# A state-space scan with four units a tile multiplied by B on TensorE instead of three, and eleven ring buffers instead of seven

### What does this kernel compute?

```python
xz = einsum(xn, in_proj_w); x_in, z = split(xz)
u = silu(causal_conv4(x_in) + conv_b)
dt_r, B, C = split(einsum(u, x_proj_w))
dt = softplus(einsum(dt_r, dt_proj_w) + dt_proj_b)
def step(h, inp):
    dA = exp(dt_t[:, :, None] * A)
    h = h * dA + (dt_t * u_t)[:, :, None] * B_t[:, None, :]
    y = einsum('bdn,bn->bd', h, C_t)
y = (ys + u * D_param) * silu(z)
return x + gate * einsum(y, out_proj_w)
```

### What was edited?

The ring has eleven buffers; four of them lie where w_out was, and w_out goes where w_inz was. The turned units are 1, 3, 5 and 7 of each tile instead of 1, 4 and 6. Z products stand in tiles 1 to 3, the folds of the gate into w_out in tiles 4 to 7, and w_out is loaded once all Z products are made. The decay of unit 1 of tile 0 is made before two copies, that of unit 1 of the later tiles in its own turn rather than at the end of the tile before. Two of the four diagonal matrices are made ahead of the loop.

```diff
--- before.py
+++ after.py
@@ -33,10 +33,10 @@
     UN = N // NU
     NG = 8
     GN = N // NG
-    WR = 7
+    WR = 11
     SLOTS = 2
     DTS = 3
-    TURNED = (1, 4, 6)
+    TURNED = (1, 3, 5, 7)
     ON_DVE = tuple(k for k in range(UN) if k not in TURNED)
     ND, NP_ = len(ON_DVE), len(TURNED)
     LAG = 3
@@ -116,7 +116,7 @@
 
         eqT, v_sb, y_sb = tiled(place("wk", TD), DT), tiled(place("wq", TD), TT), tiled(place("wv", TD), TT)
         ek, sT, xh, xmT = tiled(place("xn", TD), TT), tiled(place("ekT", TD), DT), tiled(place("q", TD), TT), tiled(place("xnT", TD), DT)
-        w_out = tiled(place("w_emb", CT * D), CT)
+        w_out = tiled(place("w_inz", CT * D), CT)
         w_dt = place("w_emb", DI, CT * D)[0:R]
         W2 = CT * D + DI
         w_xp = tiled(place("w_emb", CT * XP, W2), CT)
@@ -136,7 +136,8 @@
         b_diag = [place("w_ada", TT * NU * P, ND * NU * T + p * TT * NU * P).rearrange("p (b n t) -> p b n t", b=TT, n=NU) for p in range(NP_)]
         uy = tiled(place("xn", CT * T), CT)
         work = [tiled(a, NU) for a in [place("w_gate", NU * T, w * NU * T) for w in range(5)]
-                + [place("w_emb", NU * T, W2 + 2 * T + w * NU * T) for w in range(2)]]
+                + [place("w_emb", NU * T, W2 + 2 * T + w * NU * T) for w in range(2)]
+                + [place("w_emb", NU * T, w * NU * T) for w in range(4)]]
         assert len(work) == WR
         yT_sb, dtu_sb = place("bq", T), place("bv", T)
         dt, xd = tiled(place("ekT", DTS * T), DTS), place("att", T)
@@ -180,7 +181,7 @@
 
 
         FIRST = ["P", "D1", "T0", "Z0", "Z1"]
-        LONG = [[], ["Z2"], ["Z3"], ["Z4", "Z5"], ["Z6", "Z7"], ["A0", "A1"], ["A2", "A3"], ["M2", "M3"]]
+        LONG = [[], ["Z2", "Z3"], ["Z4", "Z5"], ["Z6", "Z7"], [], ["A0", "A1"], ["A2", "A3"], ["M2", "M3"]]
         Y_AT, T_AT, D_AT, LAST_O = 4, 6, 7, ["B0", "B1"]
 
         def short(c):
@@ -239,8 +240,9 @@
         EVACUATE_Z_AT, ADD_O_AT = (4, 6), (3, 5)
         EVACUATE_Y_AT = 4
         FINISH_AT, GATE_Y_AT = [6] * (CT - 2) + [5], [7] * (CT - 2) + [5]
-        FOLDS = {(1, 1): [0], (2, 1): [1], (3, 1): [2], (4, 1): [3], (5, 1): [4], (5, 5): [5], (6, 1): [6], (6, 5): [7]}
+        FOLDS = {(4, 2): [0], (4, 4): [1], (4, 5): [2], (4, 7): [3], (5, 5): [4], (6, 1): [5], (6, 5): [6], (7, 1): [7]}
         COPY_DTU_AT = 4
+        DIAGONALS_AT = (0, 1)
         LATE_O_AT = (6, 7)
 
         LAST = CT * UN - 1
@@ -295,11 +297,12 @@
             later = ON_DVE[1:]
             urgent = [("C", 0), ("B", later[0]), ("B", later[1]), ("C", 1), ("C", 2)]
             others = [pg for i, k in enumerate(later[2:]) for pg in (("B", k), ("C", 3 + i))]
-            for part, g in urgent + others + [("C", g) for g in range(1 + len(later), NG)] + [("B", 0)]:
+            for part, g in urgent + others + [("C", g) for g in range(1 + len(later), NG - 1)] + [("B", 0), ("C", NG - 1)]:
                 bc, to, first, s = (b_bc, ON_DVE.index(g), 0, b_in) if part == "B" else (c_bc, g, N, c_in)
                 sp_.dma_start(bc[:, to * GN:(to + 1) * GN, :],
                               bc_rows[:, (first + g * GN) * T:(first + (g + 1) * GN) * T].to_broadcast([P, GN * T])).then_inc(s[g], 16)
-            sp_.wait_ge(S["in_mm"], CT)
+            for j in range(CT):
+                sp_.wait_ge(*is_filled(f"Z{j}"))
             sp_.dma_start(w_out, by_rows(d["w_out"], CT)).then_inc(S["wout_in"], 16)
 
 
@@ -730,19 +733,18 @@
                         if u < SLOTS or not on_dve(u - SLOTS):
                             act.activation(decay_of[:, :, 0:1], zeros[:, :].rearrange("p (n a) -> p n a", a=1), ACT.Identity)
                         decays(u, decay_of, S["a_ready"])
-                    elif k != TURNED[0]:
+                    elif u != TURNED[0]:
                         decay_of_turned(u)
                     if u == 0:
                         evacuate("T0", dtuT[:, 0, :])
+                        decay_of_turned(TURNED[0])
                         act.wait_ge(S["gate_mm"], 1)
                         act.activation(gate_bc, gate_bank, ACT.Identity).then_inc(S["gate_sb"], 1)
                         act.wait_ge(S["gate_sb"], 1)
                         spread_dtu(0)
-                        decay_of_turned(TURNED[0])
                     if k == UN - 1 and c < CT - 1:
                         spread_dtu(c + 1)
                         evacuate(f"T{c + 1}", dtuT[:, (c + 1) % 2, :])
-                        decay_of_turned((c + 1) * UN + TURNED[0])
                     if u in FIRST_Z_AT:
                         j = FIRST_Z_AT.index(u)
                         evacuate(f"Z{j}", sz[:, j, :])
@@ -974,8 +976,8 @@
                     if c == 0 and k < UN - 2:
                         coming = u if on_dve(u) else made
                     else:
-                        coming = next_on_dve(u) if on_dve(u) else next_on_dve(next_on_dve(u))
-                    while u and made < min(coming, LAST) and next_on_dve(made) // UN <= (u + 1) // UN:
+                        coming = next_on_dve(u)
+                    while u and made < coming <= LAST and next_on_dve(made) // UN <= (u + 1) // UN:
                         made = next_on_dve(made)
                         times_b(made)
                     flat = lambda a: a.rearrange("p n t -> p (n t)")
@@ -1069,6 +1071,7 @@
 
             pool.wait_ge(S["dtu_copied"], 1)
             diagonals(0)
+            diagonals(1)
 
             def add_dt(c):
                 pool.wait_ge(*is_evacuated(f"D{c}"))
@@ -1097,9 +1100,8 @@
                         pool.wait_ge(c_in[k * NU // GN], 16)
                     if u < LAST:
                         pool.tensor_tensor(work[u % WR], work[u % WR], c_bc[:, NU * k:NU * (k + 1), :], ALU.mult).then_inc(S["hc_done"], 1)
-                    if u == 0:
-                        for p in range(1, NP_):
-                            diagonals(p)
+                    if u in DIAGONALS_AT:
+                        diagonals(2 + DIAGONALS_AT.index(u))
                     for o in FOLDS.get((c, k), ()):
                         if o == 0:
                             pool.wait_ge(S["gate_sb"], 1)
```

### What does the profiler show before the change?

The page is one execution under the profiler, slowest core; times in us unless marked ns, Lnnn a source line. Parts: engine busy times, 40 slices in busy tenths (PEclk is TensorE's granted clock), DMA queues, the critical chain, the costliest instruction groups (busy, mean ns, idle before and its releaser), DMA issues.

```text
span 362.1 us, 4443 instructions; the slowest of 8 cores (355.7 to 362.1 us)
## 1 busy us (share of the span) xinstructions
PE 302.2 (83%) x1614; PEld 225.0 (62%) x1614; DVE 305.3 (84%) x314; ACT 190.3 (53%) x356; POOL 234.6 (65%) x136
## 2 busy tenths in 40 slices
PE   6999689695989969873977977997979979959796
PEld 2888469542778415372766776675757656758652
DVE  5769876699659946796989999799999899999966
ACT  3633683650235325668545759755689365454400
POOL 2294622295100003976789999989999899999650
PEclk9999969999999967999699898999998999998999
DMA  8995997930000008998000000000000000000003
GB/s 200 314 311 202 324 338 262 268 161 0 2 0 3 0 7 190 210 272 314 2 2 0 0 2 0 3 0 0 3 0 0 2 0 2 0 2 0 2 1 116
DMA packets 6199, 31.80 MB, mean 88 GB/s; under 512 B 705, under 2 KB 833, under 8 KB 4130
## 3 DMA queue, kind: packets, MB, share of 16 engines
q1 hardware_dynamic: 6032, 31.39, 28.8%
q10 hardware_dynamic: 146, 0.13, 0.1%
HBM read 30.40 MB, written 1.11 MB: 87 GB/s over the span
## 4 chain that ended last, share of the span: by engine, by line
PE 42%; DVE 31%; DMA 14%; issue 7%; ACT 3%; SPq 2%; POOL 0%; DVEq 0%
DVE arena L992 15%; PE bankA L523 11%; PE bankB L538 7%; DMA arena<-bc_d 7%; DMA w_inx<-in_w_inx 6%; DVE arena L913 5%; PE bankB L457 5%; PE bankB L372 4%; DVE arena L939 3%; DVE arena L792 3%; PE bankB L510 2%; SPq L300 2%; PE bankA L331 2%; PE bankB L361 2%; PE bankB L454 1%
## 5 line engine op out<-in xcount | busy, mean ns | idle before, releaser
L1099 POOL TENSOR_TENSOR arena<-arena 128x1024 f32<-128x1024 f32 x63 | 148.3, 2363 | 20.9 <-DVE arena L992 19.8
L992 DVE TENSOR_TENSOR_SCAN arena<-bankA,arena 128x1024 f32<-128x1024 f32 x40 | 91.0, 2275 | 1.5 <-ACT bankA L707 1.1
L523 PE MATMUL bankA<-arena 128*128 128x128 f32 x384 | 53.6, 298 | 30.1 <-DVE arena L992 29.4
L523 PEld LDWEIGHTS bankA<-arena 128*128 128x128 f32 x384 | 50.1, 209 | 40.1 <-issue 39.2
L707 ACT ACTIVATE bankA<-arena,neg_a 128x511 f32<-128x511 f32 x80 | 51.7, 678 | 37.6 <-DVE arena L992 37.6
L538 PEld LDWEIGHTS bankB<-ident,arena 128*128 128x128 f32 x496 | 60.2, 148 | 11.1 <-issue 10.6
L538 PE MATMUL bankB<-ident,arena 128*128 128x128 f32 x496 | 66.1, 282 | 0.0
L992 DVE TENSOR_TENSOR_SCAN arena<-decay,bankA 128x1024 f32<-128x1024 f32 x24 | 54.6, 2276 | 2.1 <-ACT decay L707 2.1
L939 DVE TENSOR_TENSOR arena<-bankB,arena 128x1024 f32<-128x1024 f32 x39 | 47.0, 1204 | 9.3 <-PE bankB L538 6.1
L707 ACT ACTIVATE decay<-arena,neg_a 128x511 f32<-128x511 f32 x48 | 31.9, 711 | 23.1 <-DVE arena L992 20.4
L792 DVE SCALAR_TENSOR_TENSOR arena<-arena 128x1024 f32<-128x1024 f32 x20 | 36.1, 1826 | 3.4 <-issue 3.3
(11 more groups left out here) (159 smaller groups left out, 483.8 us busy)
## 6 DMA issues: line engine op xcount, KB each, us to landing
arena<-bc_d SPq DMA_DIRECT2D x13, 512.0 KB, 15.8
arena<-in_w_emb SPq DMA_DIRECT2D x4, 1024.0 KB, 22.1
arena<-in_w_ada SPq DMA_DIRECT2D x4, 1024.0 KB, 33.2
w_inx<-in_w_inx SPq DMA_DIRECT2D x1, 2048.0 KB, 22.0
arena<-in_w_gate SPq DMA_DIRECT2D x1, 2048.0 KB, 10.9
w_inz<-in_w_inz SPq DMA_DIRECT2D x1, 2048.0 KB, 16.6
arena<-in_w_out SPq DMA_DIRECT2D x1, 2048.0 KB, 28.9
arena<-in_x SPq DMA_DIRECT2D x4, 256.0 KB, 4.9
```

The costliest lines, as they stand in the source:

```text
L523: mm = pe.matmul(slot[u % SLOTS][:, n, t * P:(t + 1) * P], dtuT[:, c % 2, t * P:(t + 1) * P], b_diag[p][:, t, n, :], start=True, stop=True)
L992: dve.tensor_tensor_scan(flat(work[u % WR]), flat(decay_of), flat(put_in), 0.0, ALU.mult, ALU.add).then_inc(S["scanned"], 1)
L1099: pool.tensor_tensor(work[u % WR], work[u % WR], c_bc[:, NU * k:NU * (k + 1), :], ALU.mult).then_inc(S["hc_done"], 1)
```

### How fast was the old version?

| what | us |
| --- | --- |
| device time, median of 3 runs (366.25 to 369.93) | 366.47 |
| the profiled execution, and its span on the slowest core | 363.88, 362.1 |
| spans of the eight cores | 355.7 to 362.1 |
| busy in 180 to 330 us of the span (150 us): DVE, POOL, PE, ACT | 143.7, 142.1, 128.4, 94.9 |
| first scan of the loop starts | 141.05 |
| scan of unit 4 starts, tiles 1 to 6 | 186.35, 210.67, 236.69, 261.08, 287.13, 312.11 |

### Did it help?

New time over old: 1.0114, so slower.

The changed kernel takes 370.16 us (median of 4 runs, 369.41 to 371.06) against 366.74 us for the kernel before on the same chip: ratio 1.0114, 95% interval 1.0081 to 1.0148. It is slower by about 1%. A second chip, used for the first four experiments, gave 367.47 against 363.29 us, ratio 1.0137 (1.0105 to 1.0169).

A forecast was written before the change was run, and what follows sets the result against it. Where two Z products are spread over a tile, DVE was taken as nearly full, with PE ending the waits. 366.5 less 1 us each for tiles 0, 4 and 7 gave about 363.5 us, range 358 to 368.

The forecast's parts named there:

- 1 us in tile 0: Tile 0: earlier decay of unit 1 gains 1.1 us, a shorter B-load wait is replaced by a product wait; net about 1 us.
- 1 us in tile 4: Tile 4, without a long product: gains about 1 us, held by the folds on POOL.
- 1 us in tile 7: Tile 7, whose long products are half as long: gains about 1 us.
- The rival named in the prediction: Fourth product makes PE late in second halves too: seven tiles lose 1 us more each, about 370 us; slower by over 1%: 0.15.
- Tiles 1 to 3, 5 and 6: Tiles with Z products or other long products: DVE waits about 1.5 us, tile takes about 24.8 us, no gain in sum.
- TensorE's work between the products of units 1 and 5: Per tile: three products, four reductions and four Z halves, 15.7 us, while DVE wants unit 5 after some 14.7 us.
- the folds: Tile 4: folds on POOL were said to hold that tile's gain to about 1 us.
- the early decay of unit 1: Tile 0: this decay (1.32 us) no longer stands behind two copies, 1.1 us gained.
- The wait for the product of unit 3 behind Z0 and Z1: Tile 0: unit 3's product stands behind Z0 and Z1, 7.11 us; DVE waits for it instead of the last B load.
- The ring waits: Scan loop: DVE's 4.4 us of waits for reductions that free a ring buffer would go with eleven buffers.

The follow-up runs named there:

- the first four experiments: On one chip: changed kernel again, 367.47 us; unit 63 multiplied on DVE, 359.88; unit 63's product later in PE's order, 363.21; Z1 behind unit 3's product, 367.12.

### Why was the prediction wrong?

The prediction said 363.5 us, 3 us faster, as a sum of 1 us in tile 0, 1 us in tile 4 and 1 us in tile 7, range 358 to 368. The kernel became 1.1% slower, 370.16 against 366.74 us, outside the range.

**The main cause is the turned product of unit 63, the very last unit, and where it stands in TensorE's program.** (A turned product is the multiplication by B as TensorE makes it.) It waits for the scan of unit 61, whose PSUM slot it needs, with the last reductions and output products behind it. TensorE stood still for 2.85 us, then ran at the lower clock, and the end of the span came 19.1 us behind the last scan instead of 14.9 us. With only this unit given back to VectorE the kernel took 359.88 us where the changed one took 367.47 and the one before 363.29 us. With the same product merely moved behind 2.6 us of ready work it took 363.21 us, so its place was worth 4.3 us and the product itself the other 3.3 us.

**The step that failed: the sum had no term for the end of the kernel.** Tile 7 was priced like any other tile, as 1 us of gain for one multiplication fewer, and what follows its last scan was put at nothing. In the traces behind the last scan there were 4.2 us more. What was overlooked is that the changed list of turned units includes the last unit of the last tile, whose scan needed nothing of TensorE before. The rival named in the prediction, a loss in the second half of each tile, is not what happened: tiles 1 to 6 moved by 0.1 us together.

**Tile 7's own 1 us did not come either.** From its first scan to its last it took 21.7 us instead of 20.5 us. With the last product moved behind ready work it still took 20.7 us, 20.6 us where it was shortest. One multiplication (1.1 us) is gone, but the finish of tile 6 waits 0.90 us for transposes of TensorE that now stand behind one more product. That wait is in every trace with four turned units, with the last unit given back too, and in none with three.

**Tiles 1 to 3, 5 and 6 were right in sum, in part by luck.** The prediction added up TensorE's work between the products of units 1 and 5 (15.7 us) and said that a tile with Z products takes about 24.8 us and saves nothing. In tile 2 that stretch took 16.0 us, and tiles 2 and 3 took 24.63 and 24.88 us on all eight cores. The scan of unit 13 waited 1.37 us for its product, against about 1.5 us predicted; the 0.43 us that the scan of unit 3 of such a tile waited besides was not foreseen. But in the first trace tile 1 took 26.5 us on average, 1.4 us more than before, and tile 5 25.8 us, 0.6 us more; tile 6 took 24.63 us, 1.6 us less. The five tiles together moved from 125.9 to 126.4 us because such differences cancel. With three turned units and the rest of the change kept, tiles 1 to 3 took 23.75 us where they were shortest, so there the fourth product costs about 1 us a tile instead of saving 1.2 us; tiles 5 and 6 were longer with three, by 0.1 and 2.3 us on average.

**Tile 4 gained half of what was promised.** It has no long product, and 1 us of gain was forecast. It took 24.95 us on all eight cores; before it took 24.4 us on three and 26.0 us on five, 25.4 us on average. POOL folds the gate into four blocks of w_out there, 1.28 us each, and a multiplication by B waited 1.1 or 2.2 us, by the core, for ACT's copy of the next tile's dt*u. The prediction named the folds and took them too lightly; that they are what makes the copy late was not tested.

**Tile 0 was mis-sized.** One microsecond of gain was promised, 1.1 us of it from the early decay of unit 1. That decay is earlier (142.81 us), but the scan it serves then waits for the turned product, which starts no earlier than before. The trace of before showed it: the product ended 0.31 us ahead of the scan, so the decay could give back no more. The wait for the product of unit 3 behind Z0 and Z1, 5.28 us, was foreseen in kind, but not that it would leave no gain. In the first pair of traces tile 0 lost 2.0 us; on another chip the changed kernel took 31.0 us there, against 30.6 us in the trace of before. How much it lost differs between the traces; TensorE's granted clock between 130 and 160 us was 0.83 on the slowest core of before and 0.74 on that of after, where the two Z products took 8.79 us instead of 7.11 us. That may be the reason, but was not isolated. Moving the second of them (Z1) behind that product left the time at 367.12 us.

**The ring waits went, but the larger ring was not needed for it.** The prediction credited eleven buffers with ending DVE's waits for reductions. With four turned units those waits are gone with seven buffers as well (366.19 us against 362.50 us before, ratio 1.0092, tiles 2, 3, 4 and 6 as long to 0.03 us). That the waits for products now leave the reductions time enough fits this, but was not shown by itself.

Without the last product the change is 0.9913 (0.9872 to 0.9955) of the kernel before, 3.4 us faster, close to the 3 us of the sum. That agreement is chance: by the traces (of two chips) about 2.1 us of it lie between the first scan of tile 7 and the end, 3.2 us less behind the last scan against 1.1 us more ahead of it, and 0.7 us in tiles 1 to 6, while tile 0 and tile 7 did not give the 1 us each that the sum had.

### What carries over to other kernels?

When work moves to an engine that runs in program order, look at the first and the last unit by themselves. In the middle of this kernel the waits of the fourth products cost nothing in sum; at the end all that stands behind it is the end of the kernel. Put what is ready ahead of what waits: the same work in another order was worth 4.3 us here. A pause of TensorE close to the end can be paid twice: here 2.6 us as idle time and 1.7 us by a lower clock behind it.

### What did the runs show of the hardware?

A pause of 2.85 us, with TensorE busy for 4.71 of 7.50 us, was followed by a granted clock of 0.62 over 4.5 us, so by mostly 1.2 GHz, and the product took 2.86 us. With 7.48 of 7.50 us busy and a pause of 0.26 us the clock stayed at 1.00, that is 2.4 GHz, and the product took 2.02 us. The fall is no chance of one core: on all 32 cores of the four traces with that pause of 2.85 us the product took 2.54 to 3.65 us. The kernel before paused for 1.43 to 2.15 us ahead of its last product (TensorE busy for 5.43 of the 7.50 us ahead of it on the slowest core) and that product took 2.02 us on all eight cores, so a pause does not always bring the fall. The Trainium skill, "TensorE: Matmul & The Clock Gate", section "What's actually happening", has the clock set by how busy the engine has been lately, with 1.2 GHz for an idle and 2.4 GHz for a busy one. The pair of runs above, with the same work in two orders, agrees.
